# Stacks of shifted fields read back from DRAM instead of copied inside SBUF, in a recommendation kernel on one core

**Profile.** How to read it: one execution, slowest core, us unless ns; L and a number is a source line. 1 busy time by engine, 2 the same in 40 slices (tenths; PEclk the granted TensorE clock), 3 DMA queues, 4 the chain that set the end, 5 groups by cost and what they waited for, 6 DMA issues and landing times.

```text
span 232.9 us, 5195 instructions
## 1 busy us (share of the span) xinstructions
PE 219.5 (94%) x2142; PEld 204.3 (88%) x2142; DVE 125.0 (54%) x228; ACT 48.0 (21%) x109; POOL 113.8 (49%) x122
## 2 busy tenths in 40 slices
PE   3798988999999999999999999999999999999994
PEld 2664985989999999999999999999999998998983
DVE  6787843599762276585421666762236657721100
ACT  2022120033223401212324012123340121123002
POOL 5777777777777777777777777600000000000000
PEclk9999596799999999999999999999999999999999
DMA  6697106666111355653103565520034554300000
GB/s 192 225 351 313 10 7 194 188 175 182 42 10 8 104 158 184 182 153 89 10 7 91 159 194 179 154 87 3 0 106 138 183 163 141 102 0 3 0 3 0
DMA packets 16753, 26.14 MB, mean 112 GB/s; under 512 B 4212, under 2 KB 6697, under 8 KB 16602
## 3 DMA queue, kind: packets, MB, share of 16 engines
q1 hardware_dynamic: 11466, 20.90, 26.9%
q10 hardware_dynamic: 1616, 3.97, 5.3%
q0 software_dynamic: 3648, 0.94, 4.8%
HBM read 7.10 MB, written 0.00 MB: 31 GB/s over the span
## 4 chain that ended last, share of the span: by engine, by line
PE 68%; SPq 13%; DMA 10%; DVE 5%; issue 2%; ACT 1%; ACTq 0%; DVEq 0%
PE layer_bank L916 35%; SPq L386 9%; PE tower_bank L981 8%; DMA stacks<-x_turned 7%; PE gram_bank L836 6%; PE gram_bank L960 6%; SPq L396 4%; DMA image_sb<-image 3%; DVE pairs L690 2%; PE tower_bank L1022 2%; PE layer_bank L866 2%; DVE lookup_space L633 1%; DVE x_turned L709 1%; PE tower_bank L887 1%; PE turn_bank L887 1%
## 5 line engine op out<-in xcount | busy, mean ns | idle before, releaser
L425 POOL DMA_INDIRECT x<-tbl,idx x114 | 113.0, 991 | 35.8 <-issue 34.4
L916 PE MATMUL layer_bank<-w_t,pairs 117*128 117x128 f32 x840 | 102.2, 278 | 0.8 <-DVE pairs L690 0.2
L916 PEld LDWEIGHTS layer_bank<-w_t,pairs 117*128 117x128 f32 x840 | 96.5, 191 | 4.2 <-DVE pairs L690 2.5
L690 DVE TENSOR_TENSOR pairs<-stacks 117x512 f32<-117x512 f32 x90 | 58.1, 688 | 18.0 <-DMA stacks<-x_turned 16.3
L981 PE MATMUL tower_bank<-lookup_space,w_t 128*128 128x128 f32 x312 | 35.7, 273 | 0.0
L981 PEld LDWEIGHTS tower_bank<-lookup_space,w_t 128*128 128x128 f32 x312 | 35.1, 189 | 0.2
L701 DVE COPY lookup_space<-gram_bank 128x320 f32<-128x320 f32 x32 | 14.2, 484 | 21.8 <-PE gram_bank L960 21.7
L690 DVE TENSOR_TENSOR pairs<-x_turned,stacks 117x512 f32<-117x512 f32 x15 | 10.4, 694 | 19.9 <-DMA stacks<-x_turned 19.3
L502 ACT ACTIVATE h_rows<-layer_bank 128x512 f32<-128x512 f32 x15 | 9.0, 597 | 49.4 <-PE layer_bank L916 49.4
L513 ACT ACTIVATE lookup_space<-gram_bank 128x320 f32<-128x320 f32 x32 | 12.2, 434 | 30.4 <-PE gram_bank L960 30.4
L960 PE MATMUL gram_bank<-x_diag,h_rows 32*128 32x80 f32 x512 | 18.1, 278 | 0.0
(11 more groups left out here) (98 smaller groups left out, 148.2 us busy)
## 6 DMA issues: line engine op xcount, KB each, us to landing
stacks<-x_turned SPq DMA_DIRECT2D x38, 234.0 KB
stacks<-x_turned SPq DMA_DIRECT2D x90, 78.0 KB
w_t<-w SPq DMA_DIRECT2D x1, 2496.0 KB, 12.8
stacks<-x_turned ACTq DMA_DIRECT2D x10, 234.0 KB
x<-tbl,idx POOLq DMA_INDIRECT x114
image_sb<-image ACTq DMA_DIRECT2D x1, 880.0 KB
image_sb<-image ACTq DMA_DIRECT2D x1, 640.0 KB
wt_sb<-wt SPq DMA_DIRECT2D x1, 512.0 KB
```

The source lines that it names most:

```text
L425: nc.gpsimd.indirect_dma_start(out=x2[:, t % 2, f * DIM:(f + 1) * DIM], out_offset=None, in_=tables[f], in_offset=bass.IndirectOffsetOnAxi ...
L690: nc.vector.tensor_tensor(pairs[0:rows, pair_slot(s, n), :], plain_stack(plain, s, slice(0, rows)), other, ALU.mult).then_inc(pair_formed, 1)
L916: last = nc.tensor.matmul(L[s % 2][:, g * P:(g + 1) * P], pairs[0:rows, pair_slot(s, n), g * P:(g + 1) * P], w0_t[0:rows, n, :], start=(n ...
```

**Starting point.**

| what | value |
|---|---|
| time, median of 3 (lowest to highest) | 234.27 us (233.28 to 237.68) |
| the profiled execution: its time, its span | 234.74 us, 232.9 us |
| TensorE matmuls busy | 219.5 us (94%) |
| VectorE busy | 125.0 us (54%) |
| GpSimd busy | 113.8 us (49%) |
| ScalarE busy | 48.0 us (21%) |
| chain that ended last: TensorE, sync engine's queue, DMA | 68%, 13%, 10% |
| bytes moved by DMA, mean rate | 26.14 MB, 112 GB/s |
| mean granted TensorE clock | 0.971 of full speed |

**Reference program.**

```python
e = stack([tbl_f[ids[:, f]] for f in range(39)], axis=1)      # 512 x 39 x 16
h = e
for W in (W0, W1):                                            # 128 outputs each
    Wr = W[:, :, 0].reshape(128, 39, h.shape[1])
    h = einsum('bfd,bqd,hfq->bhd', e, h, Wr)
    outs.append(h)
z = sum(concatenate(outs, axis=1), axis=2)                    # 512 x 256
h = concatenate([z, dense_ctx], axis=1)
h = maximum(h @ W_top1 + b_top1, 0)                           # 512 x 512
h = maximum(h @ W_top2 + b_top2, 0)                           # 512 x 256
y = h @ W_top3
```

**Change tried.** The turned fields of each tile are stored to a DRAM tensor `x_cycle` of 78 rows, one store for each step; all stacks but the first step's are read from there, one transfer each, all on the sync engine's queue, where ScalarE's queue had the plain stacks of steps 1 to 3. In the head two dense blocks stand ahead of the look-ups of tile 0 and two behind four of tile 1's, the fifth look-up of tile 1 follows the turning, the selections of tile 1 stand elsewhere, and 12 warming matmuls become 4 transposes.

```diff
-LOOK_LAST = (3, 1, LOOK_EARLY + 1)
+LOOK_LAST = (2, 1, LOOK_EARLY + 1)
-SELECT_LATE = {(1, 6): (3, 4), (3, 0): (5,), (3, 6): (6,)}
-WARM = 12
+SELECT_LATE = {(0, 6): (3,), (1, 6): (4, 5), (2, 6): (6,)}
+DENSE_EARLY = 2
+WARM = 4
+CYCLE = 2 * FIELDS
...
         def fan_loads(s):
-            return BLOCKS * (s // 2 + (s % 2))
+            return s // 2 + (s % 2)
...
+        def cycle_rows(t, c, first, step):
+            start = x_cycle[t:t + 1, first:first + 1, c * COLS:c * COLS + 1]
+            wide = CHUNKS * COLS
+            return bass.AP(tensor=start.tensor, offset=start.offset, ap=[[step * wide, BLOCKS], [wide, FIELDS], [1, COLS]])
...
+            def store_turned(t, c):
+                if c == 0:
+                    sp.wait_ge(x_kept, kept_act(t))
+                    sp.wait_ge(x_kept_dve, kept_dve(t))
+                sp.dma_start(x_cycle[t, :, c * COLS:(c + 1) * COLS], turned_cols(t, c, slice(0, CYCLE))
+                             ).then_inc(cycled[c], 16)
+
+            def first_plain(plain):
+                sp.dma_start(plain_stack(plain, 0, slice(0, ROWS)),
+                             turned_cols(0, 0, slice(PLAIN[plain], PLAIN[plain] + ROWS))
+                             ).then_inc(stack_in[0][plain - 1], 16)
+
             def make_stacks(s):
                 t, c = divmod(s, CHUNKS)
-                sp.wait_ge(x_kept, kept_act(t))
-                sp.wait_ge(x_kept_dve, kept_dve(t))
+                sp.wait_ge(cycled[c], 16 * (t + 1 if c else t))
                 if s >= 2:
                     sp.wait_ge(pair_formed, NT * (s - 1))
                 def make_fan(fan):
-                    for j in range(BLOCKS):
-                        first = FANS[fan] + j
-                        sp.dma_start(fan_stack(fan, s, slice(j * FIELDS, (j + 1) * FIELDS)),
-                                     turned_cols(t, c, slice(first, first + FIELDS))
-                                     ).then_inc(stack_in[s % 2][len(PLAIN) - 1 + fan], 16)
-                if s:
-                    make_fan(0)
-                if s not in PLAIN_ACT:
-                    for plain in range(1, len(PLAIN)):
...
-                if s:
-                    make_fan(1)
-            for s in range(STEPS):
-                make_stacks(s)
+                    sp.dma_start(fan_stack(fan, s, slice(0, ROWS)), cycle_rows(t, c, FANS[fan], 1)
+                                 ).then_inc(stack_in[s % 2][len(PLAIN) - 1 + fan], 16)
+                make_fan(0)
+                for plain in range(1, len(PLAIN)):
+                    sp.dma_start(plain_stack(plain, s, slice(0, ROWS)), cycle_rows(t, c, PLAIN[plain], 0)
+                                 ).then_inc(stack_in[s % 2][plain - 1], 16)
+                make_fan(1)
+
+            sp.wait_ge(x_kept, kept_act(0))
+            sp.wait_ge(x_kept_dve, kept_dve(0))
+            first_plain(1)
+            store_turned(0, 1)
+            first_plain(3)
+            make_stacks(1)
+            for c in range(2, CHUNKS):
+                store_turned(0, c)
+            for c in range(2, CHUNKS):
+                make_stacks(c)
+            for t in range(1, BTILES):
+                for c in range(CHUNKS):
+                    store_turned(t, c)
+                for c in range(CHUNKS):
+                    make_stacks(CHUNKS * t + c)
...
-            make_plains(0)
-            make_plains(1)
-            make_plains(2)
+            first_plain(PLAIN_ACT_FIRST)
...
+            for m in range(DENSE_EARLY):
+                dense_layer(m)
             for l in range(NL):
                 look_up(0, l)
-                if l >= NL - M1:
-                    dense_layer(l - (NL - M1))
             for i in range(NS):
                 spread(1, i)
             for l in range(LOOK_EARLY - 1):
                 look_up(1, l)
+            for m in range(DENSE_EARLY, M1):
+                dense_layer(m)
             pe.wait_ge(onehot_done, NS * LOOK_TILES)
-            pe.wait_ge(ident_rounded, 1)
+            pe.wait_ge(ident_done, 1)
             for _ in range(WARM):
-                nc.tensor.matmul(L[1][:, 0:P], ident_r[:], ident_r[:], start=True, stop=True)
-            look_up(1, LOOK_EARLY - 1)
+                nc.tensor.transpose(L[1][:, 0:P], ident[:], ident[:])
             for r in range(CHUNKS):
                 turn_x(0, r)
+            look_up(1, LOOK_EARLY - 1)
...
+    x_cycle = nc.dram_tensor("x_cycle", (BTILES, CYCLE, CHUNKS * COLS), F32)
```

More of the change, by code:

```diff
@@ L9 @@
 BF16 = mybir.dt.bfloat16
-F32R = mybir.dt.float32r
 I32 = mybir.dt.int32
@@ L118, with build @@
 LOOK_MORE = LOOK_EARLY
-LOOK_LAST = (3, 1, LOOK_EARLY + 1)
+LOOK_LAST = (2, 1, LOOK_EARLY + 1)
 SELECT_EARLY = 3
-SELECT_LATE = {(1, 6): (3, 4), (3, 0): (5,), (3, 6): (6,)}
-WARM = 12
-PLAIN_ACT = (1, 2, 3)
+SELECT_LATE = {(0, 6): (3,), (1, 6): (4, 5), (2, 6): (6,)}
+DENSE_EARLY = 2
+WARM = 4
 PLAIN_ACT_FIRST = 2
+CYCLE = 2 * FIELDS
+assert FANS[-1] + BLOCKS - 1 + FIELDS <= CYCLE
 def gram_at(s):
     return 3 if s == 1 else 1
-def build(nc, ids, ids_small, tables, image, dense, w0a, w0b, w1, wt1, b1, wt2, b2, wt3, out):
+def build(nc, x_cycle, ids, ids_small, tables, image, dense, w0a, w0b, w1, wt1, b1, wt2, b2, wt3, out):
     with ExitStack() as ctx:
@@ L152, in build @@
         ident = sb("ident", [P, P])
-        ident_r = sb("ident_r", [P, P], F32R)
         x_turned = sb("x_turned", [P, 2, CHUNKS * COLS])
@@ L239, in build @@
         fans_done = sem("fans_done")
-        ident_rounded = sem("ident_rounded")
+        bias_in = sem("bias_in")
         x_kept = sem("x_kept")
@@ L248, in build @@
         stack_in = [[sem(f"stack{i}_in{slot}") for i in range(MADE)] for slot in range(2)]
+        cycled = [sem(f"cycled{c}") for c in range(CHUNKS)]
         pair_formed = sem("pair_formed")
@@ L269, in build @@
         SMALL_LOADS = 4
-        DENSE_LOADS = 3
+        DENSE_LOADS = 2
         def spread_bank(t, i):
@@ L363, in _ @@
             sp.dma_start(wt1_d[:], wt1[2 * HID:2 * HID + DENSE, :]).then_inc(dense_in, 16)
-            sp.dma_start(b1_sb[:], b1).then_inc(dense_in, 16)
+            sp.dma_start(b1_sb[:], b1).then_inc(bias_in, 16)
             sp.wait_ge(image_in, 16 * IMAGE_LOADS)
@@ L444, in repeat_fields, with first_plain @@
                                      ).then_inc(x2_done, 1)
-            def make_plains(s):
+            def first_plain(plain):
                 act.wait_ge(x_kept, kept_act(0))
                 act.wait_ge(x_kept_dve, kept_dve(0))
[L450 to L456, removed]
+                act.dma_start(plain_stack(plain, 0, slice(0, ROWS)),
+                              turned_cols(0, 0, slice(PLAIN[plain], PLAIN[plain] + ROWS))
+                              ).then_inc(stack_in[0][plain - 1], 16)
             def keep_dense(m):
                 if m == 0:
-                    act.wait_ge(dense_in, 16 * DENSE_LOADS)
+                    act.wait_ge(bias_in, 16)
                 act.wait_ge(dense_done, m + 1)
@@ L547, in keep_y @@
                 nc.scalar.activation(y_sb[0:1, t * P:(t + 1) * P], y_bank(t), ACT.Copy).then_inc(y_kept, 1)
-            act.wait_ge(ident_done, 1)
-            nc.scalar.activation(ident_r[:], ident[:], ACT.Copy).then_inc(ident_rounded, 1)
             for m in range(M1):
@@ L576, in _ @@
                         keep_y(t - 1)
-                    if s == 1 and g == 1:
-                        make_plains(3)
                 if c == CHUNKS - 1:
@@ L1149 @@
     wt3 = dram("wt3", np.asarray(inputs["W_top3"]).reshape(TOP2 // P, P).T)
+    x_cycle = nc.dram_tensor("x_cycle", (BTILES, CYCLE, CHUNKS * COLS), F32)
     out = nc.dram_tensor("y", (1, BATCH), F32, kind="ExternalOutput").ap()
-    build(nc, ids, ids_small, tables, image, dense, w0a, w0b, w1, wt1, b1, wt2, b2, wt3, out)
+    build(nc, x_cycle, ids, ids_small, tables, image, dense, w0a, w0b, w1, wt1, b1, wt2, b2, wt3, out)
     r = _run(nc, [arrays], core_ids=[0])
```

**Effect.** The kernel now needs 60.4% more time.

The changed kernel took 375.88 us (median of 4 runs, 373.49 to 377.35) against 234.72 us before. The ratio is 1.604, with a 95% interval of 1.590 to 1.617: slower by 141 us.

The account below looks back on a forecast made before the run. TensorE was taken as nearly always busy from about 50 us, so only late stacks and the head before could change: 234.3 - 2.5 (late steps) - 1.5 (first steps) + 0.5 (head) = 230.8 us, range 227.5 to 234.8.

Parts of the forecast that it names:

- five issues of 0.8 us, 4 us a step: Late steps, sync queue: estimated issue cost of a step's stacks after the change, against over 7 us a step before.
- The stores were to hide behind the second layer: Each tile: 3.2 us of stores, once per tile, covered by the 9 us in which TensorE runs the second layer.
- the detour, store and read back: First steps: step 1's stacks going through DRAM cost an estimated 3 us, less than the wait in a 7.33 us transfer.
- a gain of 1.5 us: First steps: step 0's stacks sent first, the others held behind a store, and a selection in the gap; about 1.5 us gained.
- The head was to lose 0.5 us: Head: two dense blocks (2.24 us) leave the path, two now delay the turning with ScalarE's 0.72 us copy; net loss 0.5.
- filling a gap: First steps: VectorE also takes a selection in the gap, counted within the gain of about 1.5 us.
- The waits to be removed: Late steps: TensorE's waits for late stacks, 1.1 + 1.4 us, about 2.5 us, go away.
- The way to be slower: First steps: store and read back take 6 us, late dense blocks 2 us more, giving 237 us; slower had chance 0.08.

**Why the prediction was wrong.**

Forecast were 230.8 us with a range of 227.5 to 234.8; measured were 375.88 us.

**The main cause.** Each stack is read by one transfer whose access pattern has an outermost extent of 3 (three blocks of 39 rows), and such a transfer used about three of the 16 DMA engines: with the queue backed up they showed a busy share of 0.20 at 76 GB/s, and for 86% of that time exactly three of the queue's data packets were under way. A stack of 234 KB then holds the queue for 3.1 us, a step's five stacks for 15.6 us, where TensorE has 6.42 us of layer matmuls. With the same rows read from the same DRAM tensor as consecutive rows, 117 or 39 at a time, the kernel took 264.25 us: 112 of the 141 us lost are due to this shape. The other 30 us are told below: the stores and what waits for them about 17, the reading from DRAM about 8, the new head about 4.5. The kernel before, with nothing in DRAM and its stacks 118 rows high instead of 117, took 388.32 us, so neither DRAM nor the number of transfers is needed for the loss.

The Trainium skill, page "DMA: Bandwidth & Descriptors", section "Why a DMA increments its semaphore by 16 and not by 1", says that a transfer runs on the largest number of engines up to 16 that divides the outermost extents of both its sides. The runs agree: extents of 3 and 118 (2 times 59) were slow, 117 and 39 (both multiples of 13) fast. In the traces a copy of 118 rows also leaves 11 packets under 512 B fewer than one of 117, which is 13 less 2. Which engine carried which packet no run here shows.

**The step that failed** was "five issues of 0.8 us, 4 us a step". It took the time that a queue spends issuing for the price of a transfer, and asked nothing of what carries it. The 0.8 us was the price of issuing 117 consecutive rows copied inside SBUF; in the trace of the changed kernel the first issues still cost 0.7 us, and then the line is full and each costs 3.1, so that five take 15.6 us and not 4. Merging a fan's three transfers of 39 rows into one, and reading a plain stack's 117 rows as three times the same 39, kept the bytes and lowered the engines.

**The stores were to hide behind the second layer.** They did not. With every stack copied inside SBUF in straight rows, but the stores and the waits for them kept, the kernel took 256.57 us, 1.09 of before, against 1.019 for the new head alone: about 17 us, for stores of 126 rows where the changed kernel has 78. Stacks that were issued right after the turning now wait 2.5 us for a store to land, and the change of tile had nothing to spare: before, TensorE already waited for pairs there (14 matmuls took 2.72 us at one such change, 1.6 us without a wait). Reading from DRAM instead of SBUF added about 8 us more. How the 17 us split between the wait, the bytes stored and the loss of the second issuing queue in the first steps was not tried. The forecast priced the detour, store and read back, at 3 us, once, in the first steps, and expected a gain of 1.5 us there; the first store alone took 4.41 us to land, and no run shows such a gain.

**The head was to lose 0.5 us.** Alone it lost about 4.5 us (ratio 1.010 to 1.029). Its trace shows the fields turned 0.95 us later (the last copy starts at 34.98 us instead of 34.03), which is what was foreseen, and 2.0 us in which TensorE waits for VectorE, because a selection was moved ahead of the copy that frees the gram's banks. That the selections moved was read as filling a gap; that they were put in front of something was missed. The two together are 3 us; what else is in the 4.5 us stays open, and four runs of that kernel lie from 236.85 to 241.53 us.

**The waits to be removed were real but small.** In late steps the queue had delayed TensorE by 1.1 and 1.4 us. With all reads straight, in 39 or 117 consecutive rows from DRAM, 56 matmuls of the layer in the last tile take 6.45 us where one such pass took 7.83 before. That is 1.4 us against a loss of 141.

**The way to be slower** that was named, store and read back taking 6 us instead of 3, gave 237 us. It priced latency, once; the loss is throughput, in every step. The lower clock of a TensorE that waits adds nearly as much again: 74 us of waits for pairs and, at a mean granted clock of 0.777 instead of 0.971, 60 us of slower matmuls.

**What to carry to other kernels.**

Before merging transfers, look at the outermost extent of both sides: a pattern of 3 blocks, or a count of rows like 118, without a divisor near 16, can leave most DMA engines idle. Here the stacks of a step took 15.6 us of the queue as three blocks and 15.9 us with 118 rows, instead of about 7 us, at nearly the same bytes. A queue whose issues suddenly take as long as a transfer, while the busy share of the DMA engines is low, is the sign of it. And a detour through memory is paid where its consumer starts: count the time from the producer to the first landing against the work that covers it.

**What the runs showed of the hardware.**

One row more in a copy inside SBUF (118 instead of 117) took the kernel from 234.66 to 388.32 us. About three engines' worth of transfers moved 76 GB/s, 24 GB/s an engine. The slow reads held back stores behind them on the same queue: in the changed kernel's first 60 us the wait for a store issued behind five reads is the longest piece of the chain of waits, nearly three times that for the very first store, which had no read ahead of it:

```profile
36.56 4.41 DMA x_cycle<-x_turned
...
47.46 12.33 DMA x_cycle<-x_turned
```

In a later tile, with nothing ahead of it, the first of four stores let the first reads go after 2.03 us.

Issuing a straight read from DRAM cost half of what a copy inside SBUF did. These are the first fan and plain stacks of step 1 in two kernels that differ in the source alone (sync queue; L413 three parts of a fan, L419 three plain stacks), from DRAM and then from SBUF:

```profile
42.46 1.14 SPq L413 DMA_DIRECT2D stacks<-x_cycle  x3
43.65 1.21 SPq L419 DMA_DIRECT2D stacks<-x_cycle  x3
```

```profile
44.25 2.34 SPq L413 DMA_DIRECT2D stacks<-x_turned  x3
46.64 2.39 SPq L419 DMA_DIRECT2D stacks<-x_turned  x3
```

That is 0.4 us an issue against 0.8. In a full line the gain was gone: later in the kernel that reads from DRAM six parts of fans held the queue for 4.6 to 8.2 us, against 4.78 and 5.41 us in two late steps before the change.
